# Two early tiles for each of the first three experts, in the second and the last expert layer

### What is the reference?

```python
# layer 1: first choice, then second choice on x + ALPHA * (output of the first)
h = jax.nn.relu(jnp.einsum('bld,edh->eblh', x, W1) + b1[:, None, None, :])
y = jnp.einsum('eblh,ehd->ebld', h, W2) + b2[:, None, None, :]
# layer 3
N_EXPERTS, TOP_K = (8, 2)
CAPACITY = 2 * N_TOKENS * TOP_K // N_EXPERTS      # 512; weights W, V, W_out
```

### What does the change do?

The two tuples become `(2, 2, 2)`. In layer 1 there are six early tiles as before, dealt differently to the experts; in layer 3 there are six in place of four. The third pair of early tiles, which `turn` and `turned` skipped in layer 3, is now turned as well.

```diff
 def l1(nc, G, a, handed):
-        early = Early(nc, G, ctx, sems, "e1_", took, (1, 4, 1), False)
+        early = Early(nc, G, ctx, sems, "e1_", took, (2, 2, 2), False)
 def l3(nc, G, a):
-        early = Early(nc, G, ctx, sems, "e3_", took, (2, 1, 1), True)
+        early = Early(nc, G, ctx, sems, "e3_", took, (2, 2, 2), True)
```

### What did one profiled run look like?

How to read it: one execution, slowest core, us unless ns; L and a number is a source line. 1 busy time by engine, 2 the same in 40 slices (tenths; PEclk the granted TensorE clock), 3 DMA queues, 4 the chain that set the end, 5 groups by cost and what they waited for, 6 DMA issues and landing times. The chain is left out here.

```text
span 1306.5 us, 30925 instructions
## 1 busy us (share of the span) xinstructions
PE 1200.4 (92%) x9832; PEld 970.8 (74%) x9832; DVE 831.9 (64%) x2768; ACT 491.5 (38%) x1155; POOL 453.6 (35%) x460
## 2 busy tenths in 40 slices
PE   6999999998899998999998899998899998999994
PEld 5677789986566665898887677886566665899994
DVE  6888734436677777443565589864567677656663
ACT  4555421113556555211111245554555654311110
POOL 1135632224223343633222066533134342522221
PEclk9999999997999999899999899999999999999998
DMA  8400344421412101267464300000123111355633
GB/s 275 155 18 34 105 140 154 135 67 64 135 62 75 42 35 51 100 199 250 133 215 153 98 18 2 1 2 25 57 83 98 34 43 43 101 116 148 148 56 88
DMA packets 89883, 122.71 MB, mean 94 GB/s; under 512 B 11329, under 2 KB 67009, under 8 KB 89473
## 3 DMA queue, kind: packets, MB, share of 16 engines
q1 hardware_dynamic: 50880, 57.50, 14.4%
q10 hardware_dynamic: 25632, 34.85, 8.1%
q0 software_dynamic: 13248, 28.81, 7.8%
HBM read 82.67 MB, written 40.56 MB: 94 GB/s over the span
## 5 line engine op out<-in xcount | busy, mean ns | idle before, releaser
L432 DVE TENSOR_REDUCE mha_nmax<-bank 128x2 f32<-128x512 f32 x256 | 170.1, 686 | 115.5 <-PE bank L579 91.9
L1695 PEld LDWEIGHTS bank<-f_xT,f_up 128*128 128x128 f32 x1840 | 217.7, 192 | 10.1 <-issue 5.7
L1695 PE MATMUL bank<-f_xT,f_up 128*128 128x128 f32 x1840 | 221.6, 276 | 1.0 <-DVE f_xT L1524 0.5
L322 ACT ACTIVATE l_took<-bank 128x512 f32<-128x512 f32 x256 | 138.9, 598 | 128.0 <-PE bank L587 128.0
L579 PE MATMUL bank<-l_took,mha_q 32*128 32x256 f32 x1024 | 146.3, 402 | 33.5 <-DVE mha_nmax L432 22.9
L1704 PE MATMUL bank<-f_down,f_hT 128*128 128x256 f32 x712 | 171.1, 382 | 3.6 <-DVE f_hT L1567 1.6
L579 PEld LDWEIGHTS bank<-l_took,mha_q 32*128 32x128 f32 x1024 | 90.1, 186 | 73.3 <-DVE mha_nmax L432 45.1
L1704 PEld LDWEIGHTS bank<-f_down,f_hT 128*128 128x128 f32 x712 | 127.8, 190 | 21.2 <-DVE f_hT L1567 3.9
L587 PE MATMUL bank<-l_took 32*128 32x256 f32 x1024 | 142.8, 400 | 0.7 <-ACT l_took L322 0.7
L1382 POOL DMA_INDIRECT yout<-f_y,f_to x56 | 69.0, 1232 | 184.4 <-DVE f_y L1603 80.4
L1445 ACT ACTIVATE f_hT<-bank,f_b 128x128 f32<-128x128 f32 x126 | 39.4, 363 | 222.4 <-PE bank L1695 222.4
(11 more groups left out here) (339 smaller groups left out, 2435.9 us busy)
## 6 DMA issues: line engine op xcount, KB each, us to landing
f_up<-in_W ACTq DMA_DIRECT2D x23, 512.0 KB, 4.9
l_took<-rows SPq DMA_DIRECT2D x76, 132.0 KB
f_down<-in_W ACTq DMA_DIRECT2D x18, 512.0 KB, 5.9
l_took<-rows SPq DMA_DIRECT2D x21, 264.0 KB
f_up<-in_W SPq DMA_DIRECT2D x9, 512.0 KB, 5.7
ring<-yout SPq DMA_DIRECT2D x8, 512.0 KB, 4.0
mha_ctxT<-in_ctxT SPq DMA_DIRECT2D x16, 256.0 KB, 2.9
f_down<-in_W SPq DMA_DIRECT2D x6, 512.0 KB, 6.6
```

Source lines behind the costliest of these rows:

```text
L322: act.activation(probT[:, n % SLOTS, :, :].rearrange("p c s -> p (c s)"), transposed_in(n)[:, :], ACT.Exp, scale=-1.0).then_inc(prob_ready, 1)
L432: vector.tensor_reduce(nmax[:, p, :, at], ps_s[n % 2][:, :].rearrange("p (k s) -> p k s", s=S), AX.X, ALU.min).then_inc(max_ready, 1)
L1695: ins = pe.matmul(into, up[q][i][:, c, m * P:(m + 1) * P], xT[:, c, :], start=c == 0, stop=c == DC - 1)
```

### What were the times without the change?

| | |
|---|---|
| median of three runs | 1307.86 us |
| the profiled execution | 1308.29 us, its span 1306.5 us |
| TensorE matmul busy | 1200.4 us, 92% of the span |
| mean granted TensorE clock | 0.982 |
| layer 1, first pass: tiles left to the loop, by expert in the order taken | 2, 2, 1, 3, 3, 2, 1, 1 |
| layer 3: tiles left to the loop, in the order taken | 2, 3, 3, 4, 4, and 10 for the last three together |
| layer 3: TensorE time to turn the second pair of early tiles | 0.66 us |

### What did the forecast say?

The prediction took TensorE, 92% busy, to bound both places, so the change costs the difference in tiles times a tile's period. 7.3 + 0.2 = 7.5 us more gave about 1315.4 us, range 1309.0 to 1320.5.

### Did it help?

The kernel now needs 1.4% more time.

The kernel took 1335.23 us, the median of three runs (1325.6 to 1337.08), against 1307.86 us before (1306.12 to 1318.59). The ratio of the runs is put at 1.014, with an interval of 1.0099 to 1.0181; of 1307.86 us that is 18.3 us more (12.9 to 23.7). The two medians themselves stand 27.4 us apart, which is above that interval: with three runs a side, each side spread over some 12 us, the times alone do not say which of the two is nearer to the effect. The profiled execution took 1335.23 us, its span is 1333.4 us, 26.9 us longer than the one before, and its mean granted TensorE clock is 0.973 in place of 0.982.

What follows compares the result with a forecast made beforehand.

Steps and rivals of the forecast that it cites:

- Layer 1: two tiles more in the loop, 7.3 us: Layer 1 loop, second expert: four full early tiles become two, so two more loop tiles at 3.66 us, 7.3 us more.
- Layer 3: both second tiles full, +0.2 us for both: Layer 3, second and third expert: second tiles full, moving from loop to early part; with turning, about +0.2 us.
- Layer 3: the tile that does move gives back 5.52 us: Layer 3 loop: each full second early tile takes 5.52 us off the loop and costs 5.30 us early.
- danger case: Layer 3: an expert under 256 rows after five batches computes its tile again, 5.5 us more each; 1321 us with one.
- The early scatters do not delay the loop: Layer 3: early scatters are spaced closer than the tiles and should not delay the loop; no size given.

### Why was the prediction too low?

The prediction was 1315.4 us, 7.5 us more than before, with a range to 1320.5 us; the kernel took 1335.23 us, and the measured change is 18.3 us (12.9 to 23.7) by the ratio and 27.4 us by the medians of three runs each. The main cause is early tiles that took nothing off the loops, and one scatter of zeros: 7.4 us for two such tiles in layer 1, 5.3 us for one in layer 3, and 4.5 us for an odd number of tiles in the loop of layer 3. The prediction's sum had the first of these; the second it named as a danger, the third not at all.

**Layer 1: two tiles more in the loop, 7.3 us.** This held. The second expert had four full early tiles and gave two of them back to the loop; from its pad write to the next it took 15.09 us in place of 7.65 us, 7.44 us more. The two early tiles given to the first and the third expert took nothing off the loop, as the prediction derived from how few tiles those experts have in all. With layer 1 alone changed the kernel took 8.7 us more (5.5 to 11.9).

**Layer 3: both second tiles full, +0.2 us for both.** This is the first step that failed. The prediction took it that the second and the third expert would each have a second early tile full, and so move one tile from the loop. It argued that an expert with four tiles in the end has 385 rows or more, and most likely over 256 of them after five of the eight batches. For the third expert that held, its loop went from three tiles to two. For the second it did not: its loop still has three tiles, so its second early tile was not full, costs 5.30 us and saves nothing. The prediction named this as the strongest way to a slower time, with 5.5 us for each such expert, so the size of the wasted tile was known and the likelihood was misjudged. Four tiles say only 385 rows or more, and five eighths of 385 are 241, fewer than the 256 that two full tiles need. With a second early tile for this expert alone the early part took 30.32 us in place of 25.02 us, and the loop kept its 26 tiles.

**Layer 3: the tile that does move gives back 5.52 us.** This is the second step that failed: the prediction has no term for an odd number of tiles. With both tiles moved, as it forecast, the loop would have had 24 tiles, an even number, for which the program issues no scatter of zeros (no run had 24); so the term is missing from the price of its danger case, 5.5 us for one unfilled tile, which leaves 25. The tile did come off: the loop is 6.04 us shorter with 25 tiles than with 26. But GpSimd scatters the tiles of the loop in pairs, one scatter waiting for the other, and with 25 tiles the last pair is filled up with zeros. The store of the output waits for that one as well: it begins 13.80 us after the last gate in place of 9.29 us, 4.51 us later. With a second early tile for the third expert alone, no tile wasted, the kernel took 3.5 us more (0.1 to 7.0) and its end 13.90 us. With the same early tile and one fewer for the first expert, which makes the loop even again, it took 1.5 parts in a thousand less than before (3.6 less to 0.5 more) and its end 9.32 us.

**The early scatters do not delay the loop.** No run speaks against it: with five early scatters and an even loop the loop took 137.95 us, not longer than the 139.13 us of before with four, and the end was 9.24 us.

**The sum and the range.** From the two profiled executions the change costs 7.44 us in layer 1, 10.59 - 6.04 + 4.51 = 9.06 us in layer 3 (the early part, the loop, the end) and 0.4 us for turning the third pair of early tiles, 16.9 us in all. That is inside the interval of the ratio, and 10.5 us short of the distance of the medians. The range of the prediction ended 12.6 us above the time before, half a microsecond short of its own case of one expert with an unfilled early tile, and left no room for the scatter of zeros or for the spread of the kernel itself: 25 runs of the kernel before took 1302.2 to 1319.76 us, with a granted clock of 0.986 in the shortest and 0.974 in the longest. The three runs after the change had 0.973, 0.971 and 0.979, in the order 1335.23, 1337.08 and 1325.6 us. So part of the distance between the medians goes with the clock of those runs, and part with the kernel before, whose profiled execution of 1308.29 us was quicker than 24 of those 25. In the profiled executions 10 us lie in stretches that the change does not touch. Some 4.0 us of them stand between the end of layer 2 and the first scores of layer 3, where the granted clock was 0.84 in place of 1.00; the same clock and the same 4.0 us stand in the trace of the kernel that leaves layers 0 to 2 as before and takes the time of before. The cause of the other 6 us, 3.7 of them around the start of the second pass of layer 1, stays open.

### What carries over to other kernels?

Work that is moved ahead of a decision pays only if its data are complete at that moment: read from the loop's count of tiles by expert which early tiles were taken off, and do not infer it from the final size of an expert: here two experts with three tiles each left in the loop were treated as alike, and only one of them had its next tile full in time. A loop whose helper engine works in pairs can have a price for an odd count, here 4.5 us: before one tile is taken out, count what is left, and take out two or none if the pair's second half sits on the path to the end. Where the tiles cost the same early as late, as here with 5.30 against 5.52 us, a full early tile gains next to nothing and an unfilled one loses all of its time.

### What did the runs show of the hardware?

At the end of the kernel after the change, a scatter-add of one tile (128 rows of 256 floats, 131,072 bytes) from GpSimd occupied it for 1.55 us, and the next, which waited for it, started 4.45 us after it, 2.90 us of that waiting; with the second early tile for the third expert alone it was 4.57 us. The Trainium skill, page "DMA: Bandwidth & Descriptors", section "Anatomy of one DMA — SWDGE (gpsimd) path", puts a DMA from GpSimd at about 2.0 us plus its bytes over 436,000 per us, most of the 2.0 us being the wait until the write is confirmed; worked out for this tile that is an estimate of 2.3 us. The trace agrees that the wait for completion is the larger part, 2.90 of 4.45 us, but the whole is nearly twice the estimate, and it is the measured 4.45 us that a scatter behind another cost here.

The granted clock of TensorE fell at the turn from layer 2 to layer 3 in some executions and not in others, after nearly the same work: in the 10 us ahead it was busy 8.11 us in the profiled execution after the change, where it then fell, and 8.12 us in the one before, where it stayed at 1.00. After the change both of its levels stand in the trace there: 3 us from 927.2 us read 1.00 (2.4 GHz), 3 us from 933.2 us read 0.50 (1.2 GHz). From the same copy of ScalarE (L307) to the same activation of scores (L322) in the first batches of layer 3 it took 24.6 us with the fall, after the change, and 21.3 us without, before it; two kernels that leave layers 0 to 2 as before had the fall and 24.6 us as well.
